# The shared gate-and-up product of a feed-forward stage as three float32r products of split halves

**Profile.** The page is one execution under the profiler, slowest core; times in us unless marked ns, Lnnn a source line. Parts: engine busy times, 40 slices in busy tenths (PEclk is TensorE's granted clock), DMA queues, the critical chain, the costliest instruction groups (busy, mean ns, idle before and its releaser), DMA issues.

```text
span 4165.4 us, 79245 instructions
## 1 busy us (share of the span) xinstructions
PE 3571.0 (86%) x22400; PEld 1846.2 (44%) x22400; DVE 2544.2 (61%) x5861; ACT 1999.9 (48%) x4384; POOL 1604.4 (39%) x1991
## 2 busy tenths in 40 slices
PE   8999999945546999899898898989889898898997
PEld 5555555533322444444444344444444444344443
DVE  3444444432215777677777777777677777677775
ACT  2333333311102656565565655656565565555665
POOL 1111111146645444444454444444443443444431
PEclk9999999967767999999999999999999999999999
DMA  3222222246642232232223222232222222222221
GB/s 111 91 91 91 91 88 88 81 144 147 150 89 66 51 84 65 61 73 57 77 55 80 69 62 74 54 80 65 63 70 56 80 52 79 69 61 73 55 72 45
DMA packets 273933, 323.59 MB, mean 78 GB/s; under 512 B 81520, under 2 KB 198000, under 8 KB 273280
## 3 DMA queue, kind: packets, MB, share of 16 engines
q1 hardware_dynamic: 214112, 219.98, 19.0%
q0 software_dynamic: 54816, 81.91, 8.8%
q10 hardware_dynamic: 4608, 16.78, 1.0%
HBM read 115.44 MB, written 83.92 MB: 48 GB/s over the span
## 4 chain that ended last, share of the span: by engine, by line
PE 48%; DVE 9%; issue 7%; ACT 5%; SPq 1%; ACTq 0%; DVEq 0%; POOL 0%; DMA 0%; POOLq 0%
PE ps_o L1310 14%; PE ps_m L1278 11%; PE ps_s L1297 10%; PE ps_x L1252 5%; DVE mx L1143 5%; ACT probs L1088 3%; PE ps_m L1281 2%; PE ps_s L1300 2%; PE ps_x L1324 2%; PE ps_x L1266 2%; DVE s_d L1184 1%; DVE mx L1148 1%; ACT gate L1062 1%; DVE s_d L1188 1%; ACT L1062 0%
## 5 line engine op out<-in xcount | busy, mean ns | idle before, releaser
L1143 DVE TENSOR_REDUCE mx<-ps_m 128x1 f32<-128x512 f32 (+3 forms) x3072 | 1551.3, 551 | 680.2 <-PE ps_m L1281 464.7
L1088 ACT ACTIVATE probs<-ps_s 128x512 f32<-128x512 f32 (+3 forms) x3072 | 1302.2, 494 | 642.5 <-PE ps_s L1300 467.6
L1297 PE MATMUL ps_s<-qs,ks 99*128 99x512 bf16 (+3 forms) x3072 | 892.4, 337 | 159.8 <-ACT probs L1088 113.9
L1278 PE MATMUL ps_m<-ks,qs 96*128 96x512 bf16 (+3 forms) x3072 | 933.5, 335 | 34.3 <-DVE mx L1143 25.3
L1310 PE MATMUL ps_o<-probs,v 128*32 128x512 f32 (+3 forms) x6144 | 666.4, 506 | 0.1
L1297 PEld LDWEIGHTS ps_s<-qs,ks 99*128 99x128 bf16 x3072 | 287.7, 99 | 653.2 <-ACT probs L1088 381.0
L1278 PEld LDWEIGHTS ps_m<-ks,qs 96*128 96x128 bf16 x3072 | 297.2, 99 | 543.7 <-DVE mx L1143 378.2
L388 PE MATMUL ps_gu<-xnT,w_gu 128*128 128x512 f32 x1024 | 453.9, 599 | 10.9 <-DVE act L314 10.9
L1281 PE MATMUL ps_m<-mask_qk,ident_bf 128*128 128x128 bf16 x2048 | 449.9, 224 | 0.0
L1300 PE MATMUL ps_s<-mask_kq,ident_bf 128*128 128x128 bf16 x2048 | 425.0, 222 | 0.0
L990 POOL DMA_DIRECT2D oT<-o_norm x512 | 244.3, 485 | 271.8 <-DVE o_norm L1176 252.2
(11 more groups left out here) (111 smaller groups left out, 3921.6 us busy)
## 6 DMA issues: line engine op xcount, KB each, us to landing
qs<-part SPq DMA_DIRECT2D x1280, 32.0 KB, 2.0
ks<-part SPq DMA_DIRECT2D x1280, 32.0 KB, 2.0
x_t<-in_L_attn_x_dram SPq DMA_DIRECT2D x32, 512.0 KB, 4.2
table_dram<-xn SPq DMA_DIRECT2D x32, 512.0 KB, 3.0
xnT_dram<-xnT ACTq DMA_DIRECT2D x32, 512.0 KB, 2.8
y_dram<-y_t POOLq DMA_DIRECT2D x32, 512.0 KB, 3.4
e_w_gu<-fn_expert_gate_up_w_dram SPq DMA_DIRECT2D x64, 256.0 KB, 2.9
xT<-xnT_dram SPq DMA_DIRECT2D x32, 512.0 KB, 3.9
```

What stands on the lines that cost most here:

```text
L1088: act.activation(probs[:, u % 2, h, 0:w], ps_s[:, (u * GH + h) % NBUF, 0:w], ACT.Exp, scale=HD ** -0.5).then_inc(p_done, 1)
L1143: dve.tensor_reduce(mx[:, kh, h, qt:qt + 1], ps_m[:, c % NBUF, 0:w], AX_X, ALU.max).then_inc(mx_done, 1)
L1278: last = pe.matmul(ps_m[:, c % NBUF, 0:w], qs[g][0:NT, h, qt * P:(qt + 1) * P], ks[g][0:NT, h, kh * HALF:kh * HALF + w], start=True, stop= ...
L1297: last = pe.matmul(ps_s[:, (u * GH + h) % NBUF, 0:w], ks[g][0:NT + NPART, h, kt * P:(kt + 1) * P], qs[g][0:NT + NPART, h, q0:q0 + w], star ...
```

**Starting point.**

- time, median of 3: 4164.21 us
- span of the profiled execution: 4165.4 us
- busy over the span: PE 3571.0 us (86%), DVE 2544.2 (61%), ACT 1999.9 (48%), POOL 1604.4 (39%)
- stretch 300 to 400 us, in the first stage: PE 94.00 us busy, DVE 41.42, ACT 30.92, POOL 12.12; granted clock 1.00
- stretch 900 to 1000 us, in the experts: PE 57.37 us busy, POOL 70.28; granted clock 0.67
- PE L388, gate-and-up, whole span: 1024 records, 453.9 us

**Task.**

```python
gu = x @ shared_gate_up_w                       # 256 -> 1024, float32
shared = _silu(gu[:, :Is]) * gu[:, Is:] @ shared_down_w
shared = shared * jax.nn.sigmoid(x @ shared_gate_w)
logits = x @ gate_w                             # router, 64 experts
...
return (y + shared).reshape(B, S, H)
```

**Change tried.** The weights `w_gu` and the transposed tokens `xnT` are each split into a float32r copy (`hi`) and a float32r remainder (`lo`). The product is the sum of hi x hi, lo x hi and hi x lo in one PSUM accumulation. GpSimd makes the splits: the weights once at the start, the tokens of a block while the block ahead of it is being worked on. TensorE waits for the splits before the gate-and-up product. The router still reads `xnT`, and all other products are as before.

```diff
+        w_gu_hi = sb("w_gu_hi", [P, DC, 2 * IS], F32R)
+        w_gu_lo = sb("w_gu_lo", [P, DC, 2 * IS], F32R)
...
+        xnT_hi = sb("xnT_hi", [P, 2, DC, BLK], F32R)
+        xnT_lo = sb("xnT_lo", [P, 2, DC, BLK], F32R)
...
             def _(pool):
...
+                def split(n, u, i, early):
+
+                    if not early:
+                        pool.wait_ge(gu_done, (n - 1) * NJ)
+                    for c in range(DC):
+                        pool.wait_ge(xnT_done, n * DC + (c + 1))
+                        pool.sem_inc(waited, 1)
+                        pool.tensor_copy(xnT_hi[:, u, c, :], xnT[:, u, c, :]).then_inc(hi_done, 1)
+                    for c in range(DC):
+                        pool.wait_ge(hi_done, n * DC + (c + 1))
+                        pool.sem_inc(waited, 1)
+                        pool.tensor_tensor(xnT_lo[:, u, c, :], xnT[:, u, c, :], xnT_hi[:, u, c, :].bitcast(F32),
+                                           ALU.subtract).then_inc(lo_done, 1)
+
                 def finish(n, u, i, early, last):
                     if not last:
                         invert(*following(n, u, i))
...
                     pool.dma_start(table_b[n, :, :, D:D + E], wts[:, u]).then_inc(wts_out[u], 16)
+                    if not last:
+                        split(*following(n, u, i))
                     pool.wait_ge(cum_done, n + 1)
...
                 invert(0, 0, 0, True)
+                pool.wait_ge(weights_in, 64)
+                for c in range(DC):
+                    pool.tensor_copy(w_gu_hi[:, c, :], w_gu[:, c, :]).then_inc(w_hi_done, 1)
+                for c in range(DC):
+                    pool.wait_ge(w_hi_done, c + 1)
+                    pool.tensor_tensor(w_gu_lo[:, c, :], w_gu[:, c, :], w_gu_hi[:, c, :].bitcast(F32),
+                                       ALU.subtract).then_inc(w_lo_done, 1)
+                split(0, 0, 0, True)
                 per_block(pool, finish)
...
             def _(pe):
...
+                GU_TERMS = ((w_gu_hi, xnT_hi), (w_gu_lo, xnT_hi), (w_gu_hi, xnT_lo))
...
+                    if early and u == 0:
+                        pe.wait_ge(w_lo_done, DC)
+                    pe.wait_ge(lo_done, (n + 1) * DC)
                     for j in range(NJ):
                         if not (early and u == 0 and j < 2):
                             pe.wait_ge(act_done, n * NJ + (j - 1))
                         for k in range(2):
-                            for c in range(DC):
-                                f = k * IS + j * P
-                                last = pe.matmul(ps_gu[:, j % 2, k, :], w_gu[:, c, f:f + P], xnT[:, u, c, :],
-                                                 start=(c == 0), stop=(c == DC - 1))
+                            for m, (w, xp) in enumerate(GU_TERMS):
+                                for c in range(DC):
+                                    f = k * IS + j * P
+                                    last = pe.matmul(ps_gu[:, j % 2, k, :], w[:, c, f:f + P], xp[:, u, c, :],
+                                                     start=(m == 0 and c == 0), stop=(m == len(GU_TERMS) - 1 and c == DC - 1))
                         last.then_inc(gu_done, 1)
```

More of the change, by code:

```diff
@@ L7 @@
 F32 = mybir.dt.float32
+F32R = mybir.dt.float32r
 BF16 = mybir.dt.bfloat16
@@ L98, in feed_forward @@
         xnT_done = sem("xnT_done")
+        w_hi_done = sem("w_hi_done")
+        w_lo_done = sem("w_lo_done")
+        hi_done = sem("hi_done")
+        lo_done = sem("lo_done")
         xn_out = [sem("xn_out0"), sem("xn_out1")]
```

**Outcome.** New time over old: 1.0047, so close to no change.

The kernel takes 4180.96 us (median of four runs, 4176.71 to 4183.8) against 4163.97 us before: a ratio of 1.0047, interval 1.0033 to 1.0062, so 17 us slower. The profiled execution has a span of 4180.3 us against 4165.4 us.

What follows compares the result with a forecast made beforehand. TensorE, over 90% busy in the feed-forward stage, shares the path with waits for act; 31 x 0.8 = 25 us saved, less 5 us at the start, nets about 20 us: 4144 us, range 4124 to 4166.

Steps and rivals of the forecast that it cites:

- everything behind it moves up: Feed-forward blocks: only the last gate-and-up step's 0.8 us lies on the path, so later work gains 31 x 0.8 = 25 us.
- float32r at the speed of fp32: Gate-and-up: records take 0.43 us, a step 5.1 us, about 6 us more a block, 4350 us; slower overall 0.22.
- a clock that falls in the new gaps: Feed-forward stage: TensorE's clock drops in the new gaps, acting like slow float32r records; no own size; slower overall 0.22.
- the waits for `act`: Gate-and-up: savings of the first three steps turn into waiting for the first and second act; only the last's 0.8 us counts.
- A step was to save 0.8 us: Gate-and-up step: twelve float32r records at 0.22 us take 2.65 us instead of about 3.4 us.
- The start was to cost 5 us: Kernel start: splits of weights (9 us) and first block (5 us) move the first gate-and-up from 18.0 to about 26 us; 5 charged.
- The splits were hidden: Feed-forward blocks: GpSimd's four splits take some 5 us from near 322.5 and are needed only near 333.

Runs made afterwards that it cites:

- the two paddings with long waits: Unused semaphore increments on TensorE at the attention's start: 196 in the kernel before, 4214.97 us; 256 in the changed kernel, 4205.1 us.

**Why the prediction was wrong.**

It forecast 4144 us, faster by 20, and the kernel is slower by 17 us.

**The main cause.** The change makes TensorE's code ahead of the attention longer by 196 instructions (12,544 bytes). The attention's loop then lies at another place within the packets of 16 KB in which instructions are fetched, and the jump at the loop's end waits longer: 50.4 / 13 = 3.88 us a turn instead of 41.3 / 13 = 3.18. Behind the longer wait the granted clock stays at its lower level for longer (0.50 over six microseconds instead of 0.72 in the turn compared, and 0.84 instead of 1.00 at the end of the turn), and a turn goes from 178.46 to 180.88 us. The attention takes 35.8 us more, where the stages ahead of it gave 21 back. The place of the loop is shown as the cause by two runs. With 60 idle instructions, which complete 16 KB, the changed kernel takes 4141.7 us, 20.7 us faster than the kernel before beside it. With 196 idle instructions and nothing else the kernel before has turns of 180.93 us and takes 4215 us, of which 16.5 are the idle instructions' own delay.

**How the jump waits.** TensorE fetches 169 packets in 13 turns before and after; what the place of the loop changes is how close ahead of the jump the next to last of them is asked for. It starts 4.6 to 5.0 us before the wait in the kernel before (4.0 to 4.9 with 60 idle instructions in the changed kernel, 6.9 to 10.0 with 128). It starts 0.3 to 1.2 us before the wait in the changed kernel and in the two paddings with long waits. There the packet at the jump takes 1.8 to 1.9 us on average instead of 1.2 to 1.3. In all 78 turns of the six traces TensorE goes on 1.7 to 2.5 us after the later of the two packets has landed, so the wait follows the packets. That the first of the two is the code behind the loop's end, which the jump leaves unused, is a reading: the trace does not show what a packet holds. The Trainium skill, Runtime: NRT & Kernel Launch, section Instruction fetch mechanics, says that code comes in blocks of 16 KiB fetched ahead in sequence, and that a taken jump out of the blocks at hand must wait for a fetch; the trace agrees, with 2.95 us in the turn shown before and 3.92 after. The Trainium skill, same section, calls the crossing of a block's boundary mostly hidden; here, with a packet asked for just ahead of a jump, the wait is 0.70 us longer, and the measurement decides otherwise.

**The step that failed: "everything behind it moves up".** The sum added up what the feed-forward stage saves and took the later stages as fixed, since no line of them changes. They start 21 us earlier, and the attention is then 35.8 us longer. Nothing in the prediction weighed what more instructions do to the code behind them; that term was put at nothing without a reason, and it measured 36 us. Of the two ways to the slower side that it named, one did not come about: float32r at the speed of fp32 (0.235 us a float32r matmul beside 0.43 us an fp32 record). The other, a clock that falls in the new gaps, came about on a small scale: eight of 30 blocks lost 0.8 us each to it, some 6 us in all, by which the stage still gained.

**What was right: the waits for `act`.** Only the last of the four gate-and-up steps was to shorten a block, the others' gain turning into waits for `act`, the product of silu and the up half. In the kind of block that the prediction read, the third step waits 1.94 us for it where it waited 0.68, and the fourth starts 0.06 us behind the end of `act` (313.70 to 313.76); this block saves 0.63 us. In the other kind TensorE had waited for no `act` ahead of a step, and it saves 1.04 us: there more than one step counts, which the prediction did not see.

**Sizes.** A step was to save 0.8 us, at 0.22 us a float32r matmul; at 0.235 us it saves 3.4 - 2.8 = 0.6 us. From the second block to the last, 30 blocks, the logits' copies lie (834.3 - 45.7) / 30 = 26.29 us apart before and (817.2 - 47.4) / 30 = 25.66 after: 0.63 us a block, 19 us in all, beside 25 forecast. At the full clock the two kinds of block save (0.63 + 1.04) / 2 = 0.84 us, which would be 25 us; that this meets the forecast is luck, since one kind saves less than the 0.8 us and the other more, and the falls of the clock take the difference. The start was to cost 5 us and costs 2 (the second block's logits come at 47.4 us instead of 45.7): GpSimd's copies of the weights take 1.0 us each, not 2.3. The stage's net gain is 16.8 us beside 20.

**The splits were hidden, as forecast.** Past the first block, GpSimd's two copies of 0.6 us and two subtractions of 1.25 us end 6.9 us ahead of the product that needs them.

**What stays open.** Of the 2.42 us that a turn loses, the longer wait itself is 0.70. That the clock carries the rest is read from the traces, not from a run that held the clock up with the long wait in place. In all 78 turns of the six traces the length goes with the clock behind the jump: the 26 turns with 0.72 or 0.73 over the 6 us behind the wait take 176.9 to 178.8 us, and the 52 with 0.50 to 0.56 take 180.3 to 181.5. The three kernels with the long wait have the lower value in all 39 turns, the others in 13 of 39. But the length of a single wait does not decide it: in the kernel before, a wait of 3.86 us was followed by 0.72 and a turn of 178.0 us, and one of 3.08 us by 0.50 and a turn of 180.5. What else decides in a single turn is open. The experts were 4.2 us shorter; in the padded kernels they took 372.0 to 376.2 us with no order to it, so nothing is made of that.

**What to carry to other kernels.**

Where TensorE repeats a loop whose code fills many packets of 16 KB (here 13 are fetched in a turn), more or fewer instructions ahead of it can change the time of each turn. So compare the later stages turn by turn even if no line of them was touched, and look for a wait that occurs once in a turn and has no releaser. Before a small change is judged, a few idle instructions that restore the place of the later loop tell its own effect from that of the place: here they turn +17 us into -21 us. The padding itself should stand where the engine has time: 60 increments cost nothing that shows, 256 cost 26 us.

**What had not been expected of the hardware.**

A wait that is 0.7 us longer on average went with a turn that is 2.4 us longer, as TensorE's clock was granted at its lower level for longer behind it. With the long wait the turns become nearly alike (180.6 to 181.5 us in three traces), where they had ranged from 176.9 to 181.0. Increments of a semaphore on TensorE cost up to 0.1 us each where they are not hidden: 26 us for 256, while 60 at the same place cost 0.1 us in all.
